# Global attention with one projection per rotary block, merged sums, early weights and an interleaved prologue

## What was changed

- Each block is projected once. ScalarE copies the projection from PSUM into a tile `swapped`, 32 partitions at a time with halves exchanged and signs set, and VectorE multiplies that by the sine. The rotated weights and their computation go.
- GpSimd adds VectorE's accumulator into its own (`merge_sums`), and TensorE sums one accumulator instead of two. That sum is issued ahead of the span's second rough tile, not behind it.
- The query, key and value weights are loaded in the stage before, into tiles of their own and the arena that earlier stages used. The tables come in four blocks with a semaphore each; the output weights and the other rows have semaphores of their own. ScalarE scales the query weights; GpSimd adds the output bias.
- In the prologue the order is q0, k0, k1; then for each chunk of 512 keys four rough tiles, between which the later key blocks, q1 and the values are projected. Rough tiles of unit 0 alternate between two pairs of PSUM banks, and projections between two banks.

```diff
+                load_global_weights(sp, C)
...
+def global_weights(nc, ctx, E):
+    a = E["arena"]
+    return {"wq": ctx.enter_context(nc.sbuf_tensor("globalw_wq", [P, 16, 64], F32)),
...
+def global_loads(W, G):
+    loads = [(G["wq"][:], W["L1_attn_b_Wq"].rearrange("d (h e) -> d h e", h=16)),
+             (G["wv"][:], W["L1_attn_b_Wkv"][:, 256:512])]
+    for half in range(2):
+        loads.append((G["wk"][:, :, half, :], W["L1_attn_b_Wkv"][:, 0:256].rearrange("d (h e) -> d h e", h=4)))
+    G["all_loaded"] = 16 * len(loads)
+    return loads
+def load_global_weights(sp, C):
+    for dst, src in C.pop("global_loads", ()):
+        sp.dma_start(dst, src).then_inc(C["global"]["loaded"], 16)
 def grouped_attention(nc, W, C, X, tag):
...
+    EARLY = QB + 2
+    def proj_bank(n):
+        return 4 if n < EARLY and n % 2 else 7
+    def rough_banks(r):
+        return slice(0, 2) if r < SLOTS and r % 2 else slice(5, 7)
+    def rough_tile(r):
+        s = r % SLOTS
+        return (s % QT, s // QT) if r < SLOTS else (s // CHUNKS, s % CHUNKS)
     def group_of(u):
         return u // (UNITS // KV)
...
+    rope_order = [("q", 0)] + [("k", 0, b) for b in range(QB)] + [("q", 1)]
...
-            for half in range(2):
-                loads += [(wk[:, :, half, :], W["L1_attn_b_Wkv"][:, 0:KV * HD].rearrange("d (h e) -> d h e", h=KV)),
-                          (cos[HD * half:HD * half + HD, :], W["rope_cos"]),
-                          (sin[HD * half:HD * half + HD, :], W["rope_sin"])]
+            tables = [S["tables_" + n] for n in ("first", "second", "third", "fourth")]
...
             def _(sp):
-                for dst, src in loads:
-                    sp.dma_start(dst, src).then_inc(S["loaded"], 16)
...
+                load_global_weights(sp, C)
+                sp.dma_start(rows[:], W["pair_rows"]).then_inc(S["rows_loaded"], 16)
+                sp.dma_start(bo[:], W["L1_attn_b_bo"].partition_broadcast(P)).then_inc(S["rows_loaded"], 16)
+                for b in range(QB):
+                    cols = slice(BLK * b, BLK * b + BLK)
+                    for half in (UP, DOWN):
+                        sp.dma_start(cos[half, cols], W["rope_cos"][:, cols]).then_inc(tables[b], 16)
+                        sp.dma_start(sin[half, cols], W["rope_sin"][:, cols]).then_inc(tables[b], 16)
+                sp.dma_start(wo[:], W["L1_attn_b_Wo"].rearrange("(c p) n -> p c n", p=P)).then_inc(S["wo_loaded"], 16)
...
+            def project(pe, key):
+                n = rope_no[key]
+                if n >= EARLY:
                     pe.wait_ge(S["proj_read"], n)
+                elif n >= 2:
+                    pe.wait_ge(S["proj_read"], n - 1)
                 if key[0] == "q":
                     u = key[1]
                     p, cols = u // QB, slice(BLK * (u % QB), BLK * (u % QB) + BLK)
-                    weights = (wq, wqr)[part_no][:, 2 * p:2 * p + 2, :].rearrange("d h e -> d (h e)")
+                    weights = wq[:, 2 * p:2 * p + 2, :].rearrange("d h e -> d (h e)")
                 else:
                     cols = slice(BLK * key[2], BLK * key[2] + BLK)
-                    weights = (wk, wkr)[part_no][:, key[1], :, :].rearrange("d a e -> d (a e)")
-                pe.matmul(ps[:, 7, :], weights, xnT[:, cols], start=True, stop=True).then_inc(S["proj_ps"], 1)
+                    weights = wk[:, key[1], :, :].rearrange("d a e -> d (a e)")
+                pe.matmul(ps[:, proj_bank(n), :], weights, xnT[:, cols], start=True, stop=True).then_inc(S["proj_ps"], 1)
...
+                u, (qt, c) = r // SLOTS, rough_tile(r)
...
-                if r:
+                if r > SLOTS:
                     pe.wait_ge(S["max_done"], r)
+                elif r >= 2:
+                    pe.wait_ge(S["max_done"], r - 1)
+                first_bank = rough_banks(r).start
                 for s, own in enumerate((UP, DOWN)):
-                    mm = pe.matmul(ps[:, 5 + s, :], qhh[own, u % 2, P * qt:P * qt + P],
+                    mm = pe.matmul(ps[:, first_bank + s, :], qhh[own, u % 2, P * qt:P * qt + P],
                                    khh[own, group_of(u) % 2, BLK * c:BLK * c + BLK], start=True, stop=True)
                 mm.then_inc(S["max_ps"], 1)
...
             def out_sums(pe, u):
-                pe.wait_ge(S["sum_step"], (u + 1) * len(dve_adds))
-                pe.wait_ge(S["odd_step"], (u + 1) * (TILES - len(dve_adds)))
+                pe.wait_ge(S["merged"], u + 1)
                 if u + 3 < UNITS:
-                    pe.wait_ge(S["proj_read"], 2 * rope_no["q", u + 3] + 2)
+                    pe.wait_ge(S["proj_read"], rope_no["q", u + 3] + 1)
                 elif u + 1 < UNITS:
                     pe.wait_ge(S["mrow_ready"], u + 2)
                 else:
                     pe.wait_ge(S["y_done"], u)
-                for n, sums in enumerate((acc, acc_pool)):
-                    for s, own in enumerate((UP, DOWN)):
-                        mm = pe.matmul(ps[own, 7, :], ones[:, 0:HD], sums[:, u % 2, BLK * s:BLK * s + BLK],
-                                       start=(n == 0), stop=(n == 1))
+                for s, own in enumerate((UP, DOWN)):
+                    mm = pe.matmul(ps[own, 7, :], ones[:, 0:HD], acc_pool[:, u % 2, BLK * s:BLK * s + BLK],
+                                   start=True, stop=True)
                 mm.then_inc(S["den_ps"], 1)
...
+                def values(pair):
+                    if pair < 2:
+                        pe.wait_ge(S["xnT_ready"], QB)
+                    else:
+                        pe.wait_ge(S["v_ready"], pair - 1)
+                    for e in range(2):
+                        tile = 2 * pair + e
+                        mm = pe.matmul(ps[:, 2 + pair % 2, KV * HD * e:KV * HD * (e + 1)], xnT[:, P * tile:P * tile + P],
+                                       wv[:], start=True, stop=True)
+                    mm.then_inc(S["v_ps"], 1)
+                pe.wait_ge(S["scaled"], 1)
+                pe.wait_ge(S["xnT_ready"], 1)
+                project(pe, ("q", 0))
+                project(pe, ("k", 0, 0))
+                pe.wait_ge(S["xnT_ready"], 2)
+                project(pe, ("k", 0, 1))
+                pe.wait_ge(S["xnT_ready"], QB)
                 pe.wait_ge(S["consts_ready"], 1)
-                for r in range(SLOTS):
-                    rough_scores(pe, r)
-                pe.wait_ge(S["proj_read"], 2 * rope_no["q", 1] + 2)
+                for c in range(CHUNKS):
+                    for qt in range(QT):
+                        rough_scores(pe, QT * c + qt)
+                        if qt == 1:
+                            if c + 2 < CHUNKS:
+                                project(pe, ("k", 0, c + 2))
+                            elif c + 2 == CHUNKS:
+                                project(pe, ("q", 1))
+                            values(2 * c)
+                        if qt == 3:
+                            values(2 * c + 1)
+                pe.wait_ge(S["proj_read"], rope_no["q", 1] + 1)
                 turn_max(pe, 0)
                 for r in range(SLOTS, AHEAD):
                     rough_scores(pe, r)
...
                     for j in range(SPANS):
-                        if j < 2 and u + 2 < UNITS:
+                        if j == 0 and u + 2 < UNITS:
                             pe.wait_ge(S["mrow_ready"], u + 1)
...
+                            out_sums(pe, u - 1)
                         if at + 1 + AHEAD < UNITS * SLOTS:
                             rough_scores(pe, at + 1 + AHEAD)
-                        if j == 1 and u:
-                            out_sums(pe, u - 1)
                 for i in range(2):
                     context(pe, TILES * UNITS - 2 + i)
...
+                def swap_halves(key):
+                    n = rope_no[key]
+                    act.wait_ge(S["proj_ps"], n + 1)
+                    if n:
+                        act.wait_ge(S["rope_ready"], n)
+                    for a in range(4):
+                        b = a ^ 1
+                        ins = act.activation(swapped[32 * a:32 * a + 32, :], ps[32 * b:32 * b + 32, proj_bank(n), :], ACT.Copy,
+                                             scale=1.0 if a % 2 else -1.0)
+                    ins.then_inc(S["swap_ready"], 1)
                 def round_rope(key):
                     act.wait_ge(S["rope_ready"], rope_no[key] + 1)
...
+                act.wait_ge(G["loaded"], G["all_loaded"])
+                act.activation(wq[:], wq[:], ACT.Copy, scale=SCALE).then_inc(S["scaled"], 1)
...
+                for key in rope_order[:3]:
+                    swap_halves(key)
+                    round_rope(key)
+                for c in range(CHUNKS):
+                    keep_values(2 * c)
+                    if c + 3 < EARLY:
+                        swap_halves(rope_order[c + 3])
+                    keep_values(2 * c + 1)
+                    if c + 3 < EARLY:
+                        round_rope(rope_order[c + 3])
...
```

(123 more changed lines are left out.)

33 lines of the change are left out of this document (12 added, 21 removed).

## The program it belongs to

```python
q = (x @ Wq).reshape(b, n, HEADS, DIM_HEAD).transpose(0, 2, 1, 3)
kv = (x @ Wkv).reshape(b, n, 2 * KV_HEADS, DIM_HEAD)
k = kv[:, :, :KV_HEADS].transpose(0, 2, 1, 3)
v = kv[:, :, KV_HEADS:].transpose(0, 2, 1, 3)
q = q * cos + _rotate_half(q) * sin
k = k * cos + _rotate_half(k) * sin
...
dots = jnp.einsum('bhid,bhjd->bhij', q, k) * SCALE
attn = jax.nn.softmax(dots, axis=-1)
out = jnp.einsum('bhij,bhjd->bhid', attn, v)
out = out.transpose(0, 2, 1, 3).reshape(b, n, HEADS * DIM_HEAD)
return out @ Wo + bo
```

## Baseline

| what | before |
|---|---|
| median of 3 runs | 3910.77 us (3905.14 to 3911.5) |
| the profiled execution's own time | 3910.19 us |
| span of its profile | 3908.4 us |
| PE busy over the span | 3422.6 us (88%) |
| DVE, ACT, POOL busy | 2563.9, 1828.0, 1582.6 us |
| granted TensorE clock, mean | 0.943 |

### Its profile

How to read it: one execution, slowest core, us unless ns; L and a number is a source line. 1 busy time by engine, 2 the same in 40 slices (tenths; PEclk the granted TensorE clock), 3 DMA queues, 4 the chain that set the end, 5 groups by cost and what they waited for, 6 DMA issues and landing times. The chain is left out here.

```text
span 3908.4 us, 61702 instructions
## 1 busy us (share of the span) xinstructions
PE 3422.6 (88%) x23454; PEld 2133.2 (55%) x23454; DVE 2563.9 (66%) x4849; ACT 1828.0 (47%) x3254; POOL 1582.6 (40%) x1085
## 2 busy tenths in 40 slices
PE   6999999999857326999669999999999999978997
PEld 4777777777746214777523333333333333336776
DVE  4565656565655666777657776767677766757775
ACT  2343434444323113999523333333333343339996
POOL 1212121212104002666325555656555566646664
PEclk9999999999978557999879999999999999989998
DMA  2000000000010001000100000000000000010000
GB/s 93 1 1 1 1 1 1 1 1 1 1 51 3 5 0 44 2 2 2 38 1 1 1 1 1 1 1 1 1 1 1 1 1 1 1 44 2 2 2 12
DMA packets 21485, 31.44 MB, mean 8 GB/s; under 512 B 8418, under 2 KB 17932, under 8 KB 19724
## 3 DMA queue, kind: packets, MB, share of 16 engines
q1 hardware_dynamic: 21196, 27.52, 2.3%
HBM read 26.46 MB, written 1.05 MB: 7 GB/s over the span
## 5 line engine op out<-in xcount | busy, mean ns | idle before, releaser
L2924 POOL TENSOR_TENSOR global_acc_pool<-global_acc_pool,global_probs 128x1024 f32<-128x1024 f32 x320 | 776.2, 2426 | 470.7 <-ACT global_probs L2877 453.9
L2877 ACT ACTIVATE global_probs<-global_ps 128x1024 f32<-128x1024 f32 x512 | 524.4, 1024 | 883.3 <-PE global_ps L2750 822.2
L2972 DVE TENSOR_REDUCE global_part<-global_ps 128x2 f32<-128x1024 f32 x512 | 624.5, 1220 | 429.7 <-PE global_ps L2732 429.6
L2750 PE MATMUL global_ps<-global_q,global_k 64*128 64x512 f32 x2048 | 522.4, 588 | 0.0
L2761 PE MATMUL global_ps<-global_probs,global_v 128*64 128x512 f32 x2048 | 495.7, 605 | 0.0
L2732 PE MATMUL global_ps<-global_khh,global_qhh 64*128 64x512 f32 x1024 | 324.9, 631 | 35.7 <-DVE global_part L2972 33.6
L994 DVE COPY_PREDICATED delta_Y<-delta_tri,delta_ps 128x512 f32<-128x512 uint32 x192 | 140.3, 731 | 290.9 <-PE delta_ps L533 290.9
L2748 PE MATMUL global_ps<-global_mrow,global_first 64*128 64x512 f32 x1024 | 323.6, 629 | 0.0
L900 POOL TENSOR_TENSOR delta_gm<-C_tile,delta_g 128x1024 f32<-128x1024 f32 x16 | 30.3, 1896 | 719.2 <-PE delta_ps L453 685.5
L2761 PEld LDWEIGHTS global_ps<-global_probs,global_v 128*64 128x64 f32 x2048 | 124.2, 136 | 282.6 <-issue 161.5
L2732 PEld LDWEIGHTS global_ps<-global_khh,global_qhh 64*128 64x128 f32 x1024 | 97.9, 188 | 322.7 <-DVE global_part L2972 259.1
(11 more groups left out here) (594 smaller groups left out, 6810.6 us busy)
## 6 DMA issues: line engine op xcount, KB each, us to landing
delta_cw<-in_conv_taps SPq DMA_DIRECT2D x4, 1024.0 KB, 10.5
local_tab<-in_rot_tables SPq DMA_DIRECT2D x2, 2048.0 KB, 12.3
local_tab<-in_rot_tables SPq DMA_DIRECT2D x2, 1536.0 KB, 7.9
localw_wqkv<-in_L_ffn_wqkv SPq DMA_DIRECT2D x2, 768.0 KB
delta_wqkvz<-in_L_attn_a_W_qkvz SPq DMA_DIRECT2D x1, 1024.0 KB, 5.5
local_tab<-in_rot_tables SPq DMA_DIRECT2D x2, 512.0 KB, 4.1
global_cos<-in_rope_cos SPq DMA_DIRECT2D x2, 512.0 KB, 10.5
global_sin<-in_rope_sin SPq DMA_DIRECT2D x2, 512.0 KB, 11.7
```

The lines of the kernel that those rows point to most:

```text
L2750: mm = pe.matmul(ps[:, 2 * (at % 2) + s, :], k2[own, group_of(u) % 2, P * k:P * k + P], q[own, u % 3, :], start=False, stop=True)
L2877: act.activation(probs[:, at % RING, :], ps[:, 2 * (at % 2):2 * (at % 2) + 2, :].rearrange("p b n -> p (b n)"), ACT.Exp).then_inc(S["probs ...
L2924: ins = eng.tensor_tensor(sums[:, u % 2, :], sums[:, u % 2, :], probs[:, at % RING, :], ALU.add)
L2972: dve.tensor_reduce(part[:, u % 2, r % SLOTS, :], ps[:, 5:7, :], X_AXIS, ALU.max)\
```

## A guess before measuring

It took TensorE to bound the units, busy 1433.6 of 1444.8 us. Units save 44 + 27 - 25 = 46 us and the prologue 24: 3911 - 46 - 24 = 3841 us, between 3815 and 3863.

## On the chip

New time over old: 0.9949, so faster.

| | before | after |
|---|---|---|
| median of 6 runs | 3911.14 us (3905.14 to 3911.95) | 3891.57 us (3882.78 to 3894.64) |
| ratio, 95% interval | | 0.9949 (0.9938 to 0.9961) |
| span of the profiled execution | 3908.4 us | 3881.0 us |
| start of the global stage to its first unit | 93.1 us | 64.3 us |
| first unit to the start of the next stage | 1452.4 us | 1457.9 us |

The kernel is 0.5% faster; 1.8% was forecast, and the time lies above the range. The last three rows come from start times in the two timelines. The profiled execution of the changed kernel took 3882.8 us, the shortest of its six, so the rows by span add up to 27 us and the medians to 20. The prologue gives 28.8 us, more than forecast, and the units, which were to give 46 us, give nothing.

What follows compares the result with a forecast made beforehand.

Steps and rivals of the forecast that it cites:

- TensorE bounds the units, so what leaves its list shortens them, unless a new wait takes its place: Units: TensorE is busy 1433.6 of 1444.8 us, so work taken off it shortens the stage unless a new wait arises.
- One projection less for each rotary block, 44 us: Units: 30 second query projections and 12 key blocks of the same shape go, 42 times 1.05 us, 44 us saved.
- One accumulator less to sum, 27 us: Units: TensorE no longer sums VectorE's accumulator, 0.87 us a unit, 27 us saved.
- A wait of 0.8 us a unit for the merge, 25 us: Units: TensorE waits for GpSimd's 2.43 us merge behind VectorE's later last addition, 25 us lost over 31 units.
- ScalarE's swaps fit, since it is busy 565 of 1445 us: Units: ScalarE has room for four swaps of about 0.6 us each, being busy 565 of 1445 us.
- No term for the clock: Units: the forecast cited a granted clock of 1.00 and counted no loss from a lower one.
- The prologue, 24 us: Prologue before the units: two bank pairs, rough tiles at 1.3 us, no 9.56 us table wait; units start 24 us sooner.

## Looking back

### Why the prediction was wrong

The change was forecast to save 70 us, 46 in the units and 24 in the prologue, and saved 20 by the medians. The main cause is one wait: TensorE stands for the merged sum 31 times, 1.9 us on average and 58.8 us in all, of which the last 2.4 us fall behind the units. It is that long because ScalarE's four swaps, put ahead of the unit's first exponents, delay the probabilities that GpSimd adds up, and so move GpSimd's addition onto VectorE's. With TensorE summing both accumulators again, and nothing to wait for, the kernel took 3836.6 us, 0.980 of before. With the merge kept, the swaps behind those exponents, and the rotary products and their joining later in the second span, the wait was 0.60 us and the kernel took 3826.7 us, 0.979 of before; as changed it takes 0.995.

Point by point:

- **TensorE bounds the units, so what leaves its list shortens them, unless a new wait takes its place.** Right. TensorE's busy time in the units fell by 64 us, its idle time rose from 11 to 79 us, and the units took 1444.2 us after 1440.5.
- **One projection less for each rotary block, 44 us.** Right for the work, not for all of the net gain. The first span, with the query blocks, is 32.9 us shorter over the units, the sixth, with the key blocks, 13.7 us: 46.6 us. That is 1.11 us a block, where the sum took 1.05. But the seventh gives 10.1 us back. There the key block's sine product runs beside GpSimd and takes 2.08 us, where it took 0.68, and TensorE waits for the maximum behind it. Timeline of the changed kernel:

```profile
2254.01 2.08 DVE L3047 TENSOR_TENSOR global_rot<-global_swapped,global_sin 128x512 f32<-128x512 f32 x1
...
2257.37 0.50 PE L2774 MATMUL global_ps<-global_khh,global_qhh 64*128 64x512 f32 x2 [0.65 <-DVE global_part L3063]
```

- **One accumulator less to sum, 27 us.** Right: the merge alone, added to the kernel before, shortened the units by 26 us, with no wait for it above 0.2 us in them.
- **A wait of 0.8 us a unit for the merge, 25 us.** The step that failed. It was put down to both rotary products standing ahead of VectorE's last addition. Seen from TensorE the addition does come later, 1.4 us into the second span where it came 0.2 us in; but nearly all of that is TensorE's own span being 1.14 us shorter. What the forecast left out is that GpSimd's own addition comes 1.1 us later and VectorE's then grows from 1.22 to 2.25 us. With that the merge ends 1.1 us later, and a wait of 0.6 us becomes one of 1.7, as 17 units show. In the 12 units after a key block was projected the wait is 2.2 us: there ScalarE also rounds that key block between the swaps and the exponents, which begin 3.18 us into the unit and not 2.52. The fourth unit of the changed kernel, from 2124.80 us:

```profile
2124.91 2.39 ACT L2918 ACTIVATE global_swapped<-global_ps 32x512 f32<-32x512 f32 x4 [2.55 <-PE global_ps L2759]
...
2127.32 0.63 ACT L2928 ACTIVATE global_khh<-global_k 128x512 fp32r<-128x512 f32 x1
...
2127.98 1.94 ACT L2937 ACTIVATE global_probs<-global_ps 128x1024 f32<-128x1024 f32 x2
...
2136.44 1.08 PE L2818 MATMUL global_ps<-global_acc_pool,C_tile 128*64 128x512 f32 x4 [2.23 <-POOL global_acc_pool L3009]
```

  Putting VectorE's last addition ahead of the products gained nothing (3893.6 us). With the swaps behind the exponents, and the products a span later, the addition took 1.21 us again and the wait was 0.60 us. TensorE also comes to the sum some 0.45 us sooner than before, since the change issues it ahead of a rough tile; what that place costs was not tried.
- **ScalarE's swaps fit, since it is busy 565 of 1445 us.** The reasoning behind the failed step. There was room in the average, and none at that place: 2.39 us of swaps held the first two exponents of each unit back by 1.1 us, and with them GpSimd's copy and addition. Both VectorE's and GpSimd's work had been taken at the durations of the trace before, which were those of a schedule where this pair did not overlap.
- **No term for the clock.** Before, the granted clock was 1.00 all through the units once it had risen. In the changed kernel it falls to 0.50, 1.2 GHz, in seven short stretches, each within 1 us of the end of a wait of TensorE for the merge of 2.2 us. There were 13 waits of that length in the units, one of them for a maximum, and six were followed by no such stretch. The first of the seven:

```profile
2170.00:2183.10 13.10, 10.87 (x54) 4.11 (x52) 11.32 (x10) 7.46 (x10) 6.44 (x5) 1.00 0.00 0
2183.10:2186.50 3.40, 3.40 (x10) 1.43 (x12) 1.15 (x2) 0.00 (x0) 2.67 (x1) 0.50 0.00 0
```

  These are windows of the changed kernel (us; busy us of PE, PEld, DVE, ACT, POOL; clock; DMA share; GB/s). A unit with such a stretch takes 1.6 us more than its like without, about 11 us for the seven. They are absent with the merge undone.
- **The prologue, 24 us.** Right, a little low: 28.8 us, from 93.1 to 64.3. With two pairs of banks the maxima of four rough tiles ran back to back, 1.15 us each, where one took 2.12 us and 1.3 was expected; the first three rotary blocks came 5.2 us apart, for 5.5 expected. No run changed the prologue alone. Timeline of the changed kernel:

```profile
1976.90 4.61 DVE L3063 TENSOR_REDUCE global_part<-global_ps 128x2 f32<-128x1024 f32 x4
```

Together the longer wait (56.4 us in the units where 25 were taken, 31 more), the clock (11) and the seventh span (10), less 3 us that the projections gave beyond their term, are 49 us; the units are 50 us short of their forecast. The swaps and slow products do not stop the gain by themselves: with the merge undone and all of them kept, the kernel took 3836.6 us, 0.980 of before.

In two kernels of this study the inversion of the sums came later in VectorE's list, and each time TensorE paid in the fourth span, waiting for the maximum behind it. With the sum and its inversion a span later that wait was 0.9 us and the kernel took 3865.6 us; with the joining of the rotated queries just ahead of the inversion it was 2.7 us, the fourth span grew from 6.3 to 10.0 us, and the kernel took 3938.0 us.

### What to carry to other kernels

When work moves from the busiest engine to idle ones, do not ask whether they have room on average, but what their lists hold at that moment and which result is due next: small work ahead of the first link of a chain shifts the whole chain. Durations read from a trace hold only for the overlaps of that trace, so check what a shifted VectorE or GpSimd operation will newly run beside. And treat an order of instructions as part of the change: the same instructions in another order were worth 65 us here (3891.6 and 3826.7 us), three times what the change had brought.

### What the runs showed of the hardware

In these traces VectorE operations with both inputs in SBUF and GpSimd's additions do not run side by side. In the units of the changed kernel a joining of the queries took 1.91 us beside GpSimd's work and 0.68 in the one case without; VectorE's additions took 2.25 us in the 67 cases beside it and 1.22 in the 61 without. The cosine product, one of whose inputs is in PSUM, took 0.68 us everywhere, and the reductions from PSUM 1.22, beside GpSimd or not. The Trainium skill, "SBUF — State Buffer", section "Who interferes with whom", says that VectorE with two SBUF inputs and a GpSimd instruction that reads SBUF contend for one shared read interface, and in "SBUF: two separate sides" that the later of the two blocks until the first is done. The trace agrees to about a tenth of a microsecond: VectorE's addition began at 2407.63 us, GpSimd's ended at 2408.79, 1.16 us later, and the addition took 2.25, that is 1.16 and 1.09, where it takes 1.22 alone. GpSimd pays as well: its next addition, with VectorE's joining in its way, took 2.81 us for 2.35.

The clock was the other surprise. Stretches at a granted clock of 0.50 came after single waits of 2.2 to 2.7 us with TensorE busy before and after: seven in the changed kernel's units, and 19 with the joining ahead of the inversion, where it waited 2.7 us in 29 units. They began from 0.6 us before to 1.6 us after the end of such a wait. Not every such wait was followed by one. The kernel before, whose waits there were 1.3 us at most, had none.
